# Three f16 matmuls in place of each f32 one in the first stage of a transformer block

**Profiler page.** The page is one execution under the profiler, slowest core; times in us unless marked ns, Lnnn a source line. Parts: engine busy times, 40 slices in busy tenths (PEclk is TensorE's granted clock), DMA queues, the critical chain, the costliest instruction groups (busy, mean ns, idle before and its releaser), DMA issues.

```text
span 1425.3 us, 29068 instructions
## 1 busy us (share of the span) xinstructions
PE 1353.2 (95%) x11348; PEld 661.3 (46%) x11348; DVE 1106.7 (78%) x1649; ACT 890.7 (62%) x1985; POOL 345.4 (24%) x448
## 2 busy tenths in 40 slices
PE   7999988999999999999999999999979999999997
PEld 4666643333333333333333333333336666666664
DVE  4455468988889888889888889888625877878876
ACT  2333335787787787787888788778763443444433
POOL 2000001212212212222122122121212543534434
PEclk9999977999999999999999999999999999999999
DMA  7555461221421212212212122121001122132111
GB/s 251 185 184 193 142 181 24 61 55 39 124 50 41 70 43 52 64 40 60 55 40 72 43 48 63 43 54 39 9 12 60 49 86 89 45 89 78 57 60 45
DMA packets 152313, 106.57 MB, mean 75 GB/s; under 512 B 79712, under 2 KB 139616, under 8 KB 152176
## 3 DMA queue, kind: packets, MB, share of 16 engines
q1 hardware_dynamic: 152176, 104.71, 25.8%
HBM read 62.13 MB, written 41.94 MB: 73 GB/s over the span
## 4 chain that ended last, share of the span: by engine, by line
PE 77%; DVE 10%; ACT 6%; issue 3%; POOL 1%; DMA 1%; SPq 0%; DVEq 0%; POOLq 0%; ACTq 0%
PE ps L1161 18%; PE ps L1146 12%; PE ps L1254 12%; DVE row_max L877 9%; PE ps L1080 8%; PE ps L1120 6%; PE ps L1269 5%; ACT probs L710 4%; PE ps L1201 4%; PE ps L1087 4%; PE ps L1173 3%; PE ps L1125 2%; PE ps L1239 1%; PE ps L1069 1%; ACT x_hi_rows L740 1%
## 5 line engine op out<-in xcount | busy, mean ns | idle before, releaser
L710 ACT ACTIVATE probs<-ps 128x512 f32<-128x512 f32 (+3 forms) x1536 | 641.3, 503 | 172.1 <-PE ps L1146 170.5
L877 DVE TENSOR_REDUCE row_max<-ps 128x2 f32<-128x1024 f32 (+1 forms) x512 | 569.2, 1153 | 41.4 <-PE ps L1125 20.0
L1146 PE MATMUL ps<-q_stack,k_stack 50*128 50x512 f16 (+3 forms) x1536 | 374.8, 331 | 20.1 <-ACT probs L710 13.2
L1161 PE MATMUL ps<-probs,v_ones 128*32 128x512 f32 (+3 forms) x3072 | 329.0, 500 | 4.0 <-POOL probs L617 2.7
L617 POOL TENSOR_SCALAR_AFFINE_SELECT probs<-probs 128x512 f32<-128x512 f32 x256 | 162.5, 635 | 675.7 <-ACT probs L710 673.9
L1120 PE MATMUL ps<-k_stack,q_stack 48*128 48x512 f16 (+3 forms) x1536 | 290.8, 334 | 9.0 <-DVE row_max L877 4.8
L1146 PEld LDWEIGHTS ps<-q_stack,k_stack 50*128 50x128 f16 x1536 | 109.3, 93 | 288.9 <-ACT probs L710 229.4
L639 POOL TENSOR_TENSOR h_lo<-h_sb,h_hi 128x512 f16<-128x512 f32 x96 | 119.3, 1249 | 197.1 <-ACT h_hi L759 197.1
L1125 PE MATMUL ps<-above,one_of_half 64*128 64x128 bf16 (+1 forms) x2048 | 154.5, 206 | 0.0
L1125 PEld LDWEIGHTS ps<-above,one_of_half 64*128 64x128 bf16 x2048 | 127.3, 97 | 35.0 <-issue 2.5
L751 ACT ACTIVATE silu<-ps 128x512 f32<-128x512 f32 x96 | 57.3, 597 | 135.4 <-PE ps L1254 135.4
(11 more groups left out here) (104 smaller groups left out, 1335.0 us busy)
## 6 DMA issues: line engine op xcount, KB each, us to landing
x_sb<-in_L_attn_x SPq DMA_DIRECT2D x32, 512.0 KB, 5.2
qk_parts<-parts SPq DMA_DIRECT2D x64, 256.0 KB, 2.2
q_stack<-qk_parts SPq DMA_DIRECT2D x192, 64.0 KB, 2.4
k_stack<-qk_parts SPq DMA_DIRECT2D x192, 64.0 KB, 2.4
v_rows<-v_sb SPq DMA_DIRECT2D x16, 512.0 KB, 3.0
v_flat<-v_rows SPq DMA_DIRECT2D x32, 256.0 KB, 3.2
attn_rows<-attn_sb SPq DMA_DIRECT2D x64, 128.0 KB, 2.1
v_sb<-attn_rows SPq DMA_DIRECT2D x16, 512.0 KB, 6.3
```

The lines of the kernel that those rows point to most:

```text
L710: act.activation(probs[(NS * n + s) % RING][:, j, 0:w], ps[:, 4 + use % 3, 0:w], ACT.Exp, scale=scale_of_batch).then_inc(exp_done, 1)
L877: dve.tensor_reduce(row_max[:, half, :, p, qt], banks[:, :, 0:w], AX.X, ALU.max).then_inc(s_free, 1)
L1146: pe.matmul(ps[:, 4 + use % 3, 0:w * P], k_stack[n % NG][rows, p, tile_cols(kt)], q_stack[n % NG][rows, p, q0:q0 + w * P], start=True, sto ...
L1161: last = pe.matmul(ps[32 * j:32 * j + 32, 7, c0:c0 + w * P], v_ones[n % 2][:, kt, j, :], probs[(NS * n + s) % RING][:, j, 0:w * P], start= ...
```

**Timings so far.**

- time, median of 3 runs: 1428.83 us (1426.91 to 1429.59)
- the profiled execution: 1426.97 us, span 1425.3 us
- mean granted TensorE clock: 0.984
- TensorE busy: 1353.2 us, 95% of the span
- VectorE busy: 1106.7 us, 78%
- ScalarE busy: 890.7 us, 62%
- GpSimd busy: 345.4 us, 24%
- first stage: until 193.3 us

**Reference program.**

```python
qkv = x @ W_qkv.T                      # W_qkv: (768, 256)
q, k, v = jnp.split(qkv, 3, axis=-1)   # 16 heads of 16 columns each
scores = einsum('bhqd,bhkd->bhqk', q, k) / sqrt(16)
attn = softmax(where(causal, scores, -inf))
x = layernorm(x + (attn @ v) @ W_proj.T)
x = layernorm(x + (silu(x @ wg.T) * (x @ wu.T)) @ wd.T)   # wg, wu, wd: int32 / 127
```

**Modification.** x and the weights of queries, keys and values are each multiplied by a power of two and split in two f16 parts, high and low. Each f32 product becomes three f16 ones: high by high, high by low, low by high. ScalarE makes the high parts (`split_x_hi` in SBUF, `split_w_hi` from PSUM), VectorE the low parts (`split_x_lo`, `split_w_lo`). TensorE turns both parts of x (16 f16 transposes in place of 8 f32 ones), between blocks 1 and 2 of the chunk before, no longer ahead of block 0. Since x and the weights are scaled before the product, the parts of queries and keys need no scale, the values carry one that the residual add takes out (`v_scale`), and the scales of a batch entry must be ready before its first chunk's split. `scales` moves to the end of the even chunk two before, `x_maximum` into the middle of the chunk three before. The third stage's split buffers serve the first stage too, and `a_t` has memory of its own.

```diff
+        x1_hi_rows = sb("x1_hi_rows", [P, TILES, D], F16)
...
+        x_t = [[x1_hi, x1_lo], [sb("x_t_hi", [P, KC, CH], F16), sb("x_t_lo", [P, KC, CH], F16)]]
...
+        a_t = sb("a_t", [P, KC, CH], F32)
...
# SyncE, chunk_a
-                    sp.wait_ge(xt_ready, 2 * c + 2)
-                    sp.wait_ge(x_max_done, c + 1)
+                    sp.wait_ge(x_lo_split, c + 1)
...
# ScalarE
+            def split_x_hi(c):
+                act.wait_ge(x_loaded[c % 4], 16 * (c // 4) + 16)
+                act.wait_ge(scale_ready, c // 2 + 1)
+                if c:
+                    act.wait_ge(x_lo_split, c)
+                    act.wait_ge(xt_ready, 2 * c - 1)
+                act.activation(x_rows[HI][:], x_sb[c % 4][:], ACT.Copy,
+                               scale=x_scale[:, c // 2:c // 2 + 1]).then_inc(x_hi_split, 1)
...
-                act.activation(parts[m][:, HI, :], ps[:, 2 + m, :], ACT.Copy,
-                               scale=qk_scale[:, c // 2, m // 2:m // 2 + 1]).then_inc(part_hi_done, 1)
+                act.copy(parts[m][:, HI, :], ps[:, 2 + m, :]).then_inc(part_hi_done, 1)
 
             def chunk_a(c):
                 if c + 1 < NCH:
-                    copy_xt(c + 1)
-                act.wait_ge(scale_ready, c // 2 + 1)
-                for m in range(4):
-                    part_hi(c, m)
+                    split_x_hi(c + 1)
+                part_hi(c, 0)
+                part_hi(c, 1)
+                if c + 1 < NCH:
+                    copy_xt_hi(c + 1)
+                part_hi(c, 2)
+                part_hi(c, 3)
...
-            copy_xt(0)
+            split_x_hi(0)
+            for u in EARLY_ORDER[0:2]:
+                split_w_hi(u)
+            copy_xt_hi(0)
+            for u in EARLY_ORDER[2:4]:
+                split_w_hi(u)
...
# VectorE
+            def split_x_lo(c):
+                dve.wait_ge(x_hi_split, c + 1)
+                if c:
+                    dve.wait_ge(xt_ready, 2 * c)
+                dve.scalar_tensor_tensor(out=x_rows[LO][:], in0=x_sb[c % 4][:], scalar=x_scale[:, c // 2:c // 2 + 1],
+                                         in1=x_rows[HI][:], op0=ALU.mult, op1=ALU.subtract).then_inc(x_lo_split, 1)
...
             def chunk_a(c):
                 if c + 1 < NCH:
-                    copy_xt(c + 1)
-                for m in range(4):
-                    part_lo(c, m)
+                    split_x_lo(c + 1)
+                part_lo(c, 0)
+                part_lo(c, 1)
+                if c + 1 < NCH:
+                    copy_xt_lo(c + 1)
+                if c + 3 < NCH:
+                    x_maximum(c + 3)
+                part_lo(c, 2)
+                part_lo(c, 3)
...
                 if c % 2 == 0 and c + 2 < NCH:
-                    x_maximum(c + 2)
-                    x_maximum(c + 3)
-                if c % 2 and c + 1 < NCH:
                     scales(c // 2 + 1)
...
             scales(0)
+            split_x_lo(0)
+            split_w_lo(0)
+            split_w_lo(1)
+            copy_xt_lo(0)
+            split_w_lo(2)
+            split_w_lo(3)
+            x_maximum(2)
...
-                dve.tensor_tensor(x1[par][:, 2 * k:2 * k + 2, :].rearrange("p t d -> p (t d)"), ps[:, 2 + k, :],
+                dve.scalar_tensor_tensor(out=x1[par][:, 2 * k:2 * k + 2, :].rearrange("p t d -> p (t d)"),
+                                         in0=ps[:, 2 + k, :], scalar=v_scale[:, c // 2:c // 2 + 1],
...
# TensorE
             def turn_x(c):
-                pe.wait_ge(x_loaded[c % 4], 16 * (c // 4) + 16)
+                for part, split in ((HI, x_hi_split), (LO, x_lo_split)):
+                    pe.wait_ge(split, c + 1)
+                    pe.wait_ge(xt_copied[part], c + 1)
+                    for kc in range(KC):
+                        for t in range(TILES):
+                            last = pe.transpose(bank_f16(part)[:, kc, tile_cols(t)],
+                                                x_rows[part][:, t, kc * P:(kc + 1) * P], ident_f16[:])
+                    last.then_inc(xt_ready, 1)
+
+            def queries_or_keys(c, m):
+                pe.wait_ge(qk_bank_free, 4 * c + m + 1)
                 for kc in range(KC):
+                    for w, part in ((HI, HI), (HI, LO), (LO, HI)):
+                        last = pe.matmul(ps[:, 2 + m, :], wqkv_t[w][:, kc, m * P:(m + 1) * P], x_t[c % 2][part][:, kc, :],
...
             def chunk_a(c):
+                pe.wait_ge(xt_copied[0], c + 2)
+                pe.wait_ge(xt_copied[1], c + 2)
+                queries_or_keys(c, 0)
+                queries_or_keys(c, 1)
                 if c + 1 < NCH:
                     turn_x(c + 1)
+                queries_or_keys(c, 2)
+                queries_or_keys(c, 3)
...
                         for kc in range(KC):
-                            last = pe.matmul(ps[:, 6 + k, (t % 2) * D:(t % 2 + 1) * D], x_t[c % 2][:, kc, tile_cols(t)],
-                                             wqkv_t[:, kc, 2 * D:3 * D], start=kc == 0, stop=kc == KC - 1)
+                            for part, w in ((HI, HI), (HI, LO), (LO, HI)):
+                                last = pe.matmul(ps[:, 6 + k, (t % 2) * D:(t % 2 + 1) * D],
+                                                 x_t[c % 2][part][:, kc, tile_cols(t)], wqkv_t[w][:, kc, 2 * D:3 * D],
...
+            pe.wait_ge(consts_ready, 7)
             turn_x(0)
+            pe.wait_ge(wt_lo_split, len(early_units))
```

More of the change, by code:

```diff
@@ L208, in block_kernel @@
         one_of_half = sb("one_of_half", [P, 2, P], BF16)
[L209 to L213, removed]
+        w_max = sb("w_max", [P, 1], F32)
+        w_max_all = sb("w_max_all", [P, 1], F32)
+        w_power = sb("w_power", [P, 1], F32)
+        w_scale = sb("w_scale", [P, 1], F32)
         x_max = sb("x_max", [P, NCH], F32)
@@ L291, in block_kernel @@
         wt_ready = sem("wt_ready")
-        wt_copied = [sem("wt_copied_act"), sem("wt_copied_dve")]
+        wt_hi_split = sem("wt_hi_split")
+        wt_lo_split = sem("wt_lo_split")
+        x_hi_split = sem("x_hi_split")
+        x_lo_split = sem("x_lo_split")
         late_wt_ready = sem("late_wt_ready")
@@ L661, in _, with split_w_hi, copy_xt_hi @@
                 act.sem_inc(parts_stored[m], 16)
-            def copy_xt(c):
+            def split_x_hi(c):
[6 more added lines that the diff above has]
+                               scale=x_scale[:, c // 2:c // 2 + 1]).then_inc(x_hi_split, 1)
+            def split_w_hi(u):
+                act.wait_ge(wt_ready, u + 1)
+                act.activation(wqkv_t[HI][:, u // 2, early_units[u][2]], unit_bank(early_units[u], 2 + u), ACT.Copy,
+                               scale=w_scale[:]).then_inc(wt_hi_split, 1)
+            def copy_xt_hi(c):
                 act.wait_ge(xt_ready, 2 * c + 1)
                 act.wait_ge(v_ready, 2 * c + 2)
-                act.copy(x_t[c % 2][:, 0, :], ps[:, 0, :]).then_inc(xt_copied[0], 1)
+                act.copy(x_t[c % 2][HI][:], bank_f16(0)).then_inc(xt_copied[0], 1)
             def part_hi(c, m):
@@ L776, in _ @@
             dve.wait_ge(w_loaded["qkv"], 16)
-            for which in range(2):
-                dve.tensor_reduce(w_max[:, which:which + 1], wqkv_n[:, 2 * which:2 * which + 2, :], AX.XY, ALU.max,
-                                  apply_absolute_value=True).then_inc(w_max_done, 1)
+            dve.tensor_reduce(w_max[:], wqkv_n[:], AX.XY, ALU.max, apply_absolute_value=True).then_inc(w_max_done, 1)
             def x_maximum(c):
@@ L851, in _ @@
             dve.tensor_scalar(w_scale[:], w_scale[:], 2.0, None, ALU.mult).then_inc(w_scale_step, 1)
[L852 to L854 removed]
+            dve.wait_ge(w_scale_step, 4)
             scales(0)
+            split_x_lo(0)
[5 more added lines that the diff above has]
+            x_maximum(2)
             for c in range(NCH):
@@ L1056, in _ @@
             for u, unit in enumerate(early_units):
-                turn_weights(unit, u, wt_ready)
-            pe.wait_ge(wt_copied[0], (len(early_units) + 1) // 2)
-            pe.wait_ge(wt_copied[1], len(early_units) // 2)
+                turn_weights(unit, 2 + u, wt_ready)
             pe.sem_inc(v_ready, 4)
             def turn_x(c):
-                pe.wait_ge(x_loaded[c % 4], 16 * (c // 4) + 16)
-                for kc in range(KC):
-                    pe.wait_ge(xt_copied[kc], c + 1)
-                    for t in range(TILES):
-                        last = pe.transpose(ps[:, kc, tile_cols(t)], x_sb[c % 4][:, t, kc * P:(kc + 1) * P], ident[:])
-                    last.then_inc(xt_ready, 1)
+                for part, split in ((HI, x_hi_split), (LO, x_lo_split)):
[6 more added lines that the diff above has]
+                    last.then_inc(xt_ready, 1)
@@ new lines, in queries_or_keys @@
+            def queries_or_keys(c, m):
+                pe.wait_ge(qk_bank_free, 4 * c + m + 1)
+                for kc in range(KC):
+                    for w, part in ((HI, HI), (HI, LO), (LO, HI)):
```

(17 more changed lines are left out.)

59 lines of the change are left out of this document (30 added, 29 removed).

**Outcome.** Faster: a run takes 1.4% less time than it did.

| | before | after |
|---|---|---|
| time, median | 1428.05 us | 1408.59 us (1407.22 to 1410.0) |
| ratio | | 0.9863 (95% interval 0.9846 to 0.988) |
| the profiled execution | 1426.97, span 1425.3 | 1410.0, span 1408.3 |
| first product | 14.5 us | 22.7 us |
| first stage ends | 193.3 us | 173.0 us |

In four further runs the changed kernel had 0.9873 (0.9854 to 0.9892). The forecast was 1406 in a range of 1397 to 1417. The time is 2.6 us above it and the gain 19.5 us instead of 22.

The account below looks back on a forecast made before the run. TensorE was taken to bound the first stage: first product 21.7, half clock 3.1, chunks 15 x 8.74 + 7.82, waits 7.3, sum 171.0 us against 193.3. Less 0.3 for the tail, the gain is 22.0: 1406 us, range 1397 to 1417.

**What to carry to other kernels.**

When a change puts a value computed across engines ahead of work that needed none, its cost is the chain's length minus the bounding engine's work beside it; find an idle place earlier on the same engine for the chain's steps before accepting the wait. Look at what an engine does silently before its first real operation (a table load here), since a new wait ahead of that operation takes it onto the path. Look too at what GpSimd runs beside short VectorE steps of a critical chain.

**What was not expected of the hardware.**

- A VectorE step of one column took 1.24 us instead of 0.16 beside a GpSimd cast of 1536 columns, and ended with it; a cast beside VectorE's split took 2.34 instead of 1.47.
- The same waits of TensorE, 1.28 and 0.70 us, were followed by 1.2 GHz in one kernel and by 2.4 GHz in another. So were those of 1.05 and 0.70 us, in different chunks of one execution.
- The first 16 matmuls of one and the same kernel took 8.06 us in one execution and 6.87 in another.
- From the end of the second stage to the program's end there were between 16 and 33 us at 1.2 GHz in eleven executions, and the stretch was longer by 0.3 us for each of them.
- The first all-reduce of GpSimd ran at 13.2 to 15.1 us after start, with its input ready 6 to 8 us earlier, and nothing in the profile shows what it waited for. The first product hangs on it now, so its spread of 1.9 us is on the path, where before TensorE's first product did not wait for it.
